# Passing message chunks from VectorE to ScalarE to TensorE in two halves of three tiles

**Profile.** The page is one execution under the profiler, slowest core; times in us unless marked ns, Lnnn a source line. Parts: engine busy times, 40 slices in busy tenths (PEclk is TensorE's granted clock), DMA queues, the critical chain, the costliest instruction groups (busy, mean ns, idle before and its releaser), DMA issues.

```text
span 1803.1 us, 22684 instructions
## 1 busy us (share of the span) xinstructions
PE 1432.2 (79%) x7164; PEld 663.2 (37%) x7236; DVE 1312.2 (73%) x2525; ACT 956.7 (53%) x1110; POOL 1026.5 (57%) x1070
## 2 busy tenths in 40 slices
PE   2778767777988787887887878887978778878797
PEld 1234233332543333343432332333433323334465
DVE  6787877777657688788586777886577787875634
ACT  3544443434443677677436666775446667773321
POOL 3777766566405677777055676772257767760033
PEclk8887988798898999999989999999989999999889
DMA  7776766566527577777366777783467767775443
GB/s 259 201 202 193 201 168 176 162 181 196 157 62 226 168 223 220 225 224 217 85 202 201 210 219 201 212 256 93 128 206 229 219 202 221 215 230 204 167 146 110
DMA packets 119098, 343.29 MB, mean 190 GB/s; under 512 B 20712, under 2 KB 24892, under 8 KB 118718
## 3 DMA queue, kind: packets, MB, share of 16 engines
q0 software_dynamic: 85248, 278.41, 53.1%
q1 hardware_dynamic: 32318, 60.78, 10.5%
q10 hardware_dynamic: 1408, 2.56, 0.5%
HBM read 323.61 MB, written 19.96 MB: 191 GB/s over the span
## 4 chain that ended last, share of the span: by engine, by line
PE 52%; DVE 19%; ACT 16%; issue 6%; DMA 3%; POOL 3%; DVEq 1%; ACTq 0%; POOLq 0%
PE ps L1843 46%; ACT ring L1625 15%; DVE ring L1036 10%; PE ps L1915 4%; POOL ring L843 2%; DVE lg L1092 1%; DVE ring L1379 1%; DMA x_table<-ring 1%; DVE onehot L1027 1%; PE ps L1999 1%; DVEq L1079 1%; DVE aggT L1451 1%; DMA zT<-pair_table,token_i 1%; DMA stage<-x_table,idxT 1%; DMA ring<-in_x 0%
## 5 line engine op out<-in xcount | busy, mean ns | idle before, releaser
L843 POOL DMA_INDIRECT ring<-x_table,idxT x1014 | 984.3, 971 | 594.5 <-issue 289.0
L1036 DVE SCALAR_TENSOR_TENSOR ring<-ps,wT,ring 128x512 f32<-128x512 f32 x930 | 628.5, 744 | 14.2 <-DMA ring<-x_table,idxT 7.1
L1843 PE MATMUL ps<-ring,onehot 128*32 128x512 f32 x2028 | 367.8, 651 | 263.4 <-ACT ring L1625 256.8
L1625 ACT ACTIVATE ring<-ring 128x3072 f32<-128x3072 f32 x161 | 444.1, 2759 | 203.6 <-DVE ring L1036 203.6
L1670 ACT ACTIVATE zT<-ps 128x512 f32<-128x512 f32 x336 | 196.0, 599 | 227.7 <-PE ps L1843 225.2
L1843 PE MATMUL ps<-ring,zT 128*128 128x512 bf16 x1014 | 258.6, 382 | 5.6
L1843 PEld LDWEIGHTS ps<-ring,onehot 128*32 128x32 f32 x2028 | 72.9, 113 | 457.3 <-ACT ring L1625 321.6
L1092 DVE TENSOR_REDUCE lg<-ps 128x128 f32<-128x512 f32 x208 | 142.8, 687 | 104.9 <-PE ps L1915 88.2
L1843 PE MATMUL ps<-zT,xT 128*32 128x512 f32 (+2 forms) x752 | 197.9, 613 | 0.0
L1843 PE MATMUL ps<-w,zT 128*125 128x512 f32 (+2 forms) x320 | 144.1, 614 | 16.0 <-ACT zT L1757 16.0
L1843 PE MATMUL ps<-aggT,w 128*128 128x256 f32 (+2 forms) x512 | 146.4, 437 | 9.2 <-issue 4.0
(11 more groups left out here) (317 smaller groups left out, 1362.7 us busy)
## 6 DMA issues: line engine op xcount, KB each, us to landing
ring<-x_table,idxT POOLq DMA_INDIRECT x1014, 4.1
zT<-slot_table SPq DMA_DIRECT2D x36, 312.5 KB
w<-in_L_gnn_W SPq DMA_DIRECT2D x8, 1024.0 KB, 11.0
ring<-in_L_ffn_W SPq DMA_DIRECT2D x16, 512.0 KB, 9.2
x_table<-ring SPq DMA_DIRECT2D x24, 250.0 KB
x_table<-ring SPq DMA_DIRECT2D x9, 256.0 KB
stage<-in_x ACTq DMA_DIRECT2D x9, 256.0 KB
pair_table<-mix SPq DMA_DIRECT2D x9, 256.0 KB
```

Source lines behind the costliest of these rows:

```text
L843: gp.indirect_dma_start(out=to, out_offset=None, in_=table[:, :], in_offset=bass.IndirectOffsetOnAxis(ap=idx, axis=0)).then_inc(done, 16)
L1036: ins = v.scalar_tensor_tensor(out=at[:, u, :], in0=terms[:, :], scalar=wT[:, c, u:u + 1], in1=at[:, u, :], op0=ALU.mult, op1=ALU.add)
L1625: a.activation(at, at, ACT.Relu).then_inc(relu_done, 1)
L1843: return nc.tensor.matmul(o, lhsT, rhs, start=start, stop=stop)
```

**Old kernel.**

| | before |
|---|---|
| time, median of 3 runs | 1813.83 us (1808.64 to 1816.49) |
| the profiled execution's own time | 1804.86 us |
| its span in the trace | 1803.1 us |
| granted clock of PE, mean | 0.931 |
| PE busy | 1432.2 us (79%) |
| DVE busy | 1312.2 us (73%) |
| ACT busy | 956.7 us (53%) |
| POOL busy | 1026.5 us (57%) |
| Relu of a whole chunk on ACT | 161 times, 2759 ns each |
| indirect gathers on POOL | 1014 times, 971 ns each |

**Reference program.**

```python
def _gine_layer(x, src, dst, edge_attr, eps, We, be, W1, b1, gamma, beta, W2, b2):
    e = edge_attr @ We + be
    m = jax.nn.relu(x[src] + e)
    agg = jax.ops.segment_sum(m, dst, num_segments=x.shape[0])
    h = ((1.0 + eps) * x + agg) @ W1 + b1
    mu = jnp.mean(h, axis=0)
    var = jnp.mean(jnp.square(h - mu), axis=0)
    h = (h - mu) * jax.lax.rsqrt(var + BN_EPS) * gamma + beta
    h = jax.nn.relu(h)
    return jax.nn.relu(h @ W2 + b2)
...
xn = _layernorm(x)                                   # x: 1250 x 512, f32
x = x + gnn(xn, 4 layers, 40000 edges sorted by dst) + mix(xn)   # mix: linear attention, 8 heads
x = x + ffn(_layernorm(x))                           # 8 experts, the best one for each row
```

**Patch.** Chunks that are neither the single-tile one, nor sorted (prefetched), nor the last two of a layer are now handed on in two parts, tiles 0 to 2 and tiles 3 to 5. DVE signals `summed` behind each part, ACT runs one Relu of 128x1536 for each part in place of one of 128x3072 and signals `relu_done` behind each, and PE waits for a part just before that part's matmuls. That is 50 chunks in layer 0 and 34 in each of layers 1 to 3, 152 in all. In `group_sums` the wait for `parts_out` now stands ahead of that for `relu_done`.

```diff
--- before.py
+++ after.py
@@ -107,9 +107,19 @@
     def early_at(e):
         return min(j for j, es in EARLY_MIXED.items() if e in es)
 
+    FIRST_PART = U // 2
+
+    def parts_of(l, j):
+
+        if j == 0:
+            return [range(1)]
+        if is_sorted(l, j):
+            return [range(U)]
+        return [range(FIRST_PART), range(FIRST_PART, U)]
+
     def l_sums(l, j):
 
-        return JB[l] - l * FINE + j
+        return sum(len(parts_of(m, i)) for m in range(l + 1) for i in range(j if m == l else NJ[m] - FINE))
 
     def slot_of(l, j):
         return (j - 1) % RING[l]
@@ -1045,8 +1055,8 @@
                     v.wait_ge(short_got, (l + 1) * 16)
                 else:
                     v.wait_ge(got[slot_of(l, j)], GOT[l, j])
-                tiles = range(1) if j == 0 else range(LEAD, U) if is_sorted(l, j) else range(U)
-                add_tiles(l, j, tiles).then_inc(summed, 1)
+                for part in [range(LEAD, U)] if is_sorted(l, j) else parts_of(l, j):
+                    add_tiles(l, j, part).then_inc(summed, 1)
 
             def add_ahead(l, j):
 
@@ -1620,9 +1630,10 @@
 
             def relu(l, j):
 
-                a.wait_ge(summed, l_sums(l, j) + 1)
-                at = rows_of(l, j)
-                a.activation(at, at, ACT.Relu).then_inc(relu_done, 1)
+                for p, part in enumerate(parts_of(l, j)):
+                    a.wait_ge(summed, l_sums(l, j) + p + 1)
+                    at = rows_of(l, j)[:, part.start:part.stop, :]
+                    a.activation(at, at, ACT.Relu).then_inc(relu_done, 1)
 
             def parts_copy(l, j):
 
@@ -1873,14 +1884,15 @@
             def group_sums(l, j):
 
                 k, b, tiles = slot_of(l, j), j % 2, 1 if j == 0 else U
-                pe.wait_ge(relu_done, l_sums(l, j) + 1)
 
                 if JB[l] + j >= 2:
                     pe.wait_ge(parts_out, JB[l] + j - 1)
-                for u in range(tiles):
-                    g = u % G
-                    ins = mm(ps[b][g * WIN:(g + 1) * WIN, :], onehot[:, k, u, :],
-                             rows_of(l, j)[:, u, :], u < G, u + G >= tiles)
+                for p, part in enumerate(parts_of(l, j)):
+                    pe.wait_ge(relu_done, l_sums(l, j) + p + 1)
+                    for u in part:
+                        g = u % G
+                        ins = mm(ps[b][g * WIN:(g + 1) * WIN, :], onehot[:, k, u, :],
+                                 rows_of(l, j)[:, u, :], u < G, u + G >= tiles)
                 ins.then_inc(parts_done, 1)
 
             def fine_sums(l, j):
```

**Predicted.** Back-to-back gathers on POOL, 7.5 us a chunk, were taken to set the pace, with room in layer 0. Layers 0 to 3 give 20 + 3 + 6 + 6 = 35 us off 1814 us: 1780 us, range 1760 to 1804.

**Effect.** Change in run time: -3.1%.

| | before | after |
|---|---|---|
| time, median of 10 runs each, taken together | 1813.67 us (1801.87 to 1821.18) | 1757.1 us (1751.5 to 1759.6) |
| ratio after to before | | 0.9688, 95% interval 0.9663 to 0.9714 |
| the profiled execution's own time | 1804.86 us | 1756.25 us |
| its span | 1803.1 us | 1754.5 us |

The change took 56.6 us off by the medians, 48.6 us by the two spans: the profiled execution of before is one of its shorter ones, 8.8 us under its median, that of after only 0.9 us under.

The account below looks back on a forecast made before the run.

Parts of the forecast that it names:

- the term for layer 0: Layer 0: ACT's Relu is 9.5% of the chain, some 15 passes, 40 us at most; half counted, 20 us off.
- The small term for layer 1: Layer 1: gathers back to back at 1.26 us set the pace, so only a shorter tail, 3 us off.
- A pass is worth about 3 us: Chunk passing straight through DVE, ACT, PE: half the Relu, 1.4 us, and half of PE's matmuls, 1.8 us, leave the path.
- Layers 2 and 3 at 6 us each: Layers 2 and 3: gathers at 1.31 and 1.32 us, 10 us or so above the floor each; 6 us off each.
- The way in which it would have ended slower: ACT's in-order path, layers 1 to 3: 102 chunks add 17 us, PE wins nothing back, 1831 us; slower by over 0.5%: 0.04.

**Why the prediction was wrong.**

The forecast was 35 us off, 1780 us with a range of 1760 to 1804 us. Measured were 56.6 us off (1757.1 us against 1813.67 us). The mechanism and the direction were right; the term for layer 0, 20 us, was too small: that layer gave 34.6 us. The small term for layer 1 was near for a wrong reason.

The main cause of the gain is the shorter way of a chunk through DVE, ACT and PE in layer 0. There a chunk goes straight from one engine to the next, and behind DVE's last sum the fold of its window began after 3.43 us instead of 6.41 us at PE's lower clock level (granted clock 0.50), and after 2.56 us instead of 4.69 us at its full clock. Layer 0 fell from 520.8 to 486.2 us, 34.6 of the 48.6 us between the two profiled executions, and with the halves in layer 0 alone it was 484.7 us.

**A pass is worth about 3 us: right where it was read, too much elsewhere.** Half of the Relu and half of PE's matmuls were to leave the path, 1.4 + 1.8 us; measured were 2.98 us at the like place. But the 1.8 us are half of a row of 3.63 us that ran at half the clock; the same twelve matmuls take 1.91 us at the full clock, and there the pass became 2.13 us shorter. Both handings count: with PE made to wait for both halves layer 0 kept 15.7 us of the gain, with ACT made to wait for all six tiles 17.0 us.

**"I count half, 20 us" in layer 0: the term that was mis-sized.** The prediction took the time of ACT's Relu on the chain of waits, 40 us, for the most that could be won, and halved it for what DVE, PE's side jobs and the gathers would take up. But 40 us is the Relu alone; the other part of its own pass, PE's matmuls, had no place in this sum (15 passes of 3 us would be 45 us). The chain shows both: between the profiled executions ACT's Relu on it fell by 22 us and PE's matmuls and folds by 23 us, 45 us together, of which other pieces took back about 10 us and not half. POOL's wait for PE fell from 50.1 to 14.0 us and the gathers' spacing from 1.44 to 1.30 us, near its 1.25 us, but they took hardly anything back: leaving out a sixth of them made layer 0 only 5.7 us shorter still. The discount had no row behind it.

**A part of PE's share goes with its clock,** of which the prediction said nothing. The granted clock of layer 0 rose from 0.87 to 0.91, so the time at the lower level fell from about 116 to 75 us (added up from the profile in slices of 2 us). PE's busy time in each slice times the missing share of the clock gives 43 us before and 33 us after: an estimate of 10 us less of PE's work in layer 0. PE stood for shorter stretches before the chunks' matmuls (97.2 us of waits for the Relu, the longest 8.1 us, against 69.3 us and 4.9 us). No run changed the clock in layer 0 alone, so how much of the 34.6 us is due to it stays open.

**Layer 1 gives 3 us and no more because the gathers run back to back: a small gain forecast for a wrong reason.** By the profiled pair it was 2.0 us longer; two other executions with whole chunks in it took 368.0 and 368.6 us, beside which the changed kernel's 364.2 us are 4 us shorter. The trace showed gathers every 1.26 us, just their own 0.95 + 0.30 us, and the prediction took them for the floor. With a sixth of the gathers left out, layer 1 of the changed kernel took 364.1 us beside 364.2 us. POOL was full and did not bind. What held the loop was PE's lanes: a chunk's matmuls have 32 columns each and run four side by side; six tiles and two tiles picked from SBUF are two rounds, and three and three tiles leave two rounds behind the second Relu, 1.89 us where the whole chunk had 1.91 us. On the layer's chain the Relu fell by 22 us and PE's matmuls, with a further round for the first half, rose by 24 us. With four and two tiles it is one round and the kernel takes 1737.2 us. Only then do the gathers bind: leaving some out takes a further 13.3 us off layer 1. That the forecast for this layer was near is luck.

**Layers 2 and 3 at 6 us each: near, by the profiled pair.** They gave 8.6 and 6.7 us. But layers 1 to 3 with whole chunks took 1120.3, 1132.5 and 1138.6 us in three profiled executions that ran the same instructions in full or but for some gathers, and 1107.0 to 1107.7 us in three with halves; the profiled before is the shortest of these. So the gain of 13.3 us that its rows show is the low end, and by the other two it is 25 to 32 us. The prediction subtracted from a median of 1814 us what it had read in an execution of 1804.86 us, which had 8.8 us less to lose. This accounts for what the medians show beyond the spans, 56.6 against 48.6 us; in which layer it lies was not seen. Over its executions the kernel before was longer where its granted clock was lower (1819.4 and 1820.9 us at 0.922, 1804.8 and 1804.6 us at 0.933 and 0.934).

**The way in which it would have ended slower** was ACT's 152 further fixed costs with nothing won back by PE. With PE made to wait for both halves layers 1 to 3 took 1146.8 us, 8.2 us more than whole chunks did in the kernel with halves in layer 0 alone, half of the 17 us that the prediction set for it (from a row of 128x512 that reads PSUM, not SBUF); PE's clock was lower there too, so the cause of the 8.2 us is not shown. With PE's early start the same cost was outweighed.

**Left open.** Halves in layer 0 alone gave 25.3 us, in layers 1 to 3 alone 12.9 us, together 56.6 us. The 18 us between are not explained. PE's granted clock is a candidate: over whole executions its median was 0.927 in the kernel before, 0.935 and 0.932 in the two halves of the change, and 0.945 in the whole, so it too rose more than the two parts together. Matmuls put into PE's waits raised it from 0.95 to 0.97 in layers 2 and 3 without moving the total, and their own cost hides what it gave.

**What to carry to other kernels.**

An engine whose instructions follow each other without a wait is not yet the floor: take a sixth of its work away and see. Here two loops ran at the same 7.5 us a chunk, and the full POOL was the one that did not bind.

When a step is priced by a row of PE, look at the clock of that row: the same twelve matmuls took 3.63 us at one place and 1.91 us at another. And a bound read from one engine's share of the chain leaves out what the change takes off the other engines of the same path.

Cut a chunk where its consumer's rounds end, not in the middle. With four lanes and six tiles, three and three leave a lane empty and a round behind; four and two were worth a further 20 us.

Where a chunk passes straight through three engines, both handings must overlap: each alone kept about half of layer 0's gain, and the handing from DVE to ACT alone, with PE waiting, left the whole kernel where it was.

**What the runs showed of the hardware.**

Matmuls with 32-column weights into different 32-partition windows of PSUM run side by side, here in four lanes (two of different lanes start at 708.29 and 708.30 us). For 128x512 in f32 at the full clock the two matmuls of a tile start 0.43 us apart, so a round is about 0.85 us. Behind the last Relu one round less made 0.74 us (1.89 and 1.15 us). A round that fills only three lanes is not cheaper for it: cutting the six tiles three and three raised PE's busy time in layer 1 from 296.8 to 325.6 us with the same matmuls; four and two brought it back to 301.5 us.

Twelve matmuls of 128x512 with 32-column weights took 1.91 us at a granted clock of 1.00 and 3.63 us at 0.50; the fold behind them 0.66 and 1.12 us.

One ACT Relu of 128x3072 takes 2.76 us, two of 128x1536 issued one after the other 2.85 us, and the two of 128x2048 and 128x1024 also 2.85 us: 0.09 us for the further instruction when nothing parts them, half of the 0.17 us worked out from single instructions. A half that stands alone takes 1.48 us, so two parted ones are 0.20 us more than the whole.
